# Spreading per-head inverse softmax sums by TensorE instead of by a broadcast load

## What was changed

The inverse sums of a batch are loaded as 16 rows, one per head, in one transfer for each kind. A constant matrix of ones and zeros is added to the constants of the third set, which are loaded in this stage. TensorE multiplies it with the 16 rows and so writes the sums, spread over 128 partitions, into the PSUM banks that the projection of the same kind fills afterwards. VectorE multiplies the outputs by them, reading PSUM. GpSimd's multiplication is gone. The first spreading waits for the constants.

```diff
+        own = np.zeros((P, KC * P))
+        own[np.arange(HID) // HD, np.arange(HID)] = 1.0
+        put("own_head", own)
...
-    N_LOAD, N_IN = 2 * KC, 3
+    N_LOAD, N_IN = KC + 1, 3
...
+        inv = [[t.sb(f"g_inv{p}{kind}", [H, S]) for kind in range(2)] for p in range(N_IN)]
...
                         sp.dma_start(oT[q][kind][:, c, :], heads[:, 0:HD, :]).then_inc(loaded[q][kind], 16)
-                        sp.dma_start(sums[q][kind][:, c, :],
-                                     inv_dram[kind][b * H + c * (P // HD):b * H + (c + 1) * (P // HD), :]
-                                     .unsqueeze(1).broadcast_to([P // HD, HD, S])).then_inc(loaded[q][kind], 16)
+                    sp.dma_start(inv[q][kind][:, :], inv_dram[kind][b * H:(b + 1) * H, :]).then_inc(loaded[q][kind], 16)
...
-            def scale(b, kind):
-                pool.wait_ge(loaded[b % N_IN][kind], 16 * N_LOAD * (b // N_IN + 1))
-                nc.gpsimd.tensor_tensor(oT[b % N_IN][kind][:, :, :], oT[b % N_IN][kind][:, :, :],
-                                        sums[b % N_IN][kind][:, :, :], ALU.mult).then_inc(scaled, 1)
...
-                if b + PAR < B:
-                    scale(b + PAR, FFN)
                 if b:
                     inv_std(b - 1, 1)
                     shift_of(b - 1)
-                if b + PAR < B:
-                    scale(b + PAR, ATTN)
...
+            def spread_sums(b, kind):
+                if b and kind == FFN:
+                    pe.wait_ge(by_gate, b)
+                if b and kind == ATTN:
+                    pe.wait_ge(gated, b)
+                pe.wait_ge(norm_in, 16 * N_NORM)
+                pe.wait_ge(loaded[b % N_IN][kind], 16 * N_LOAD * (b // N_IN + 1))
+                at = cst_cols2["own_head"][0]
+                for c in range(KC):
+                    last = nc.tensor.matmul(ps[:, (2 if kind == ATTN else 0) + c, :], cst2[0:H, at + c * P:at + (c + 1) * P],
+                                            inv[b % N_IN][kind][:, :], start=True, stop=True)
+                last.then_inc(sums_spread, 1)
...
+            spread_sums(0, FFN)
+            spread_sums(0, ATTN)
             project_ffn(0)
             project_attn(0)
             for b in range(B + 2):
                 if b + 1 < B:
+                    spread_sums(b + 1, FFN)
+                    spread_sums(b + 1, ATTN)
                     project_ffn(b + 1)
...
+            def scale(b):
+                for n, kind in enumerate((FFN, ATTN)):
+                    o = oT[b % N_IN][kind]
+                    dve.wait_ge(loaded[b % N_IN][kind], 16 * N_LOAD * (b // N_IN + 1))
+                    dve.wait_ge(sums_spread, 2 * b + n + 1)
+                    nc.vector.tensor_tensor(o[:, :, :], ps[:, (2 if kind == ATTN else 0):(4 if kind == ATTN else 2), :], o[:, :, :], ALU.mult).then_inc(scaled, 1)
...
+            scale(0)
             for b in range(B + 2):
                 if b < B:
                     gate(b)
                 if 1 <= b <= B:
                     first_moments(b - 1)
+                if b + 1 < B:
+                    scale(b + 1)
                 if b >= 2:
                     choose(b - 2)
```

More of the change, by code:

```diff
@@ L886, in gate_layer0 @@
         x, x1 = ([t.sb(f"g_{n}{p}", [P, NBLK, HID]) for p in range(PAR)] for n in ("x", "x1"))
-        oT, sums = ([[t.sb(f"g_{n}{p}{kind}", [P, KC, S]) for kind in range(2)] for p in range(N_IN)] for n in ("oT", "sum"))
+        oT = [[t.sb(f"g_oT{p}{kind}", [P, KC, S]) for kind in range(2)] for p in range(N_IN)]
+        inv = [[t.sb(f"g_inv{p}{kind}", [H, S]) for kind in range(2)] for p in range(N_IN)]
         last_sums = t.sb("g_last_sums", [P, 2, S * H // P])
@@ L910, in gate_layer0 @@
         ends_tile, diagonal, ones = t.sb("g_ends_tile", [NTILE, 2]), t.sb("g_diagonal", [NTILE, 2 * NTILE]), t.sb("g_ones", [NTILE, P])
+        sums_spread = t.sem("g_sums_spread")
         sums_in, inverted, inverse_out = (t.sem("g_" + n) for n in ("sums_in", "inverted", "inverse_out"))
@@ L1036, in shift_of @@
                 nc.gpsimd.tensor_scalar(shift[:, :], shift[:, :], -1.0, None, ALU.mult).then_inc(pool_step, 1)
-            for b in range(PAR):
-                for kind in (FFN, ATTN):
-                    scale(b, kind)
             for b in range(B + 1):
@@ L1108, in score @@
                 last.then_inc(score_ready, 1)
+            def spread_sums(b, kind):
[10 more added lines that the diff above has]
+                last.then_inc(sums_spread, 1)
             def project_ffn(b):
                 pe.wait_ge(scaled, 2 * b + 1)
-                if b:
-                    pe.wait_ge(by_gate, b)
                 project(b, FFN, y_projected)
@@ L1117, in project_attn @@
                 pe.wait_ge(scaled, 2 * b + 2)
-                if b:
-                    pe.wait_ge(gated, b)
                 project(b, ATTN, s_projected)
+            spread_sums(0, FFN)
+            spread_sums(0, ATTN)
             project_ffn(0)
```

## The program it belongs to

```python
def attend(q, k, v):                      # for _L0_attn_ref and _L0_ffn_ref alike
    scores = einsum('bqhd,bkhd->bhqk', q, k) * scale
    probs = softmax(where(causal, scores, -big), axis=-1)
    return einsum('bhqk,bkhd->bqhd', probs, v).reshape(b, s, HID)

xn = _layernorm(x)
s = attend(...) @ w_o                     # _L0_attn_ref
g = _silu(attend(...) @ Wp)               # _L0_ffn_ref
x = x + s * g
xn = _layernorm(x)                        # then layer 1 on xn
s = _L1_attn_ref(xn, ...)
g = _silu(_L1_ffn_ref(xn, ...))           # normalises again, picks one of 64 tiles per token, splines
x = x + s * g
```

## The kernel as it stood

| what | value |
|---|---|
| median of 3 runs | 2788.39 us (2787.04 to 2791.76) |
| the profiled execution | 2795.08 us, its span 2793.0 us |
| TensorE busy | 2509.4 us (90%) |
| VectorE busy | 1964.8 us (70%) |
| ScalarE busy | 1582.3 us (57%) |
| GpSimd busy | 748.2 us (27%) |
| first and last use of the scaled outputs in the gate stage | 947.8 and 1106.8 us |

### Its profile

How to read it: one execution, slowest core, us unless ns; L and a number is a source line. 1 busy time by engine, 2 the same in 40 slices (tenths; PEclk the granted TensorE clock), 3 DMA queues, 4 the chain that set the end, 5 groups by cost and what they waited for, 6 DMA issues and landing times.

```text
span 2793.0 us, 50068 instructions
## 1 busy us (share of the span) xinstructions
PE 2509.4 (90%) x17700; PEld 1874.4 (67%) x17700; DVE 1964.8 (70%) x6385; ACT 1582.3 (57%) x2877; POOL 748.2 (27%) x875
## 2 busy tenths in 40 slices
PE   4886997999999566599999999999999999999997
PEld 2443332333333255378888889999999999999997
DVE  3443875777777259678888887677676767777775
ACT  2554675777777323356556555555555655555553
POOL 4876464511212264111111111111111111111111
PEclk9987998999999888599999999999999999999999
DMA  2566555533332366411121211101101012010100
GB/s 81 174 207 172 167 187 160 185 110 110 110 109 73 79 229 236 180 42 41 43 82 46 88 61 31 37 28 59 49 23 41 24 40 69 22 43 22 41 13 10
DMA packets 142933, 246.03 MB, mean 88 GB/s; under 512 B 29792, under 2 KB 102624, under 8 KB 137568
## 3 DMA queue, kind: packets, MB, share of 16 engines
q1 hardware_dynamic: 128736, 215.02, 24.2%
q0 software_dynamic: 13952, 27.82, 3.1%
HBM read 158.13 MB, written 84.62 MB: 87 GB/s over the span
## 4 chain that ended last, share of the span: by engine, by line
PE 47%; DVE 7%; ACT 2%; issue 2%; DMA 0%; POOL 0%; SPq 0%; DVEq 0%; POOLq 0%
PE ps L1594 11%; PE ps L1687 7%; PE ps L1670 6%; PE ps L1658 6%; PE ps L1580 6%; PE ps L1647 4%; PE ps L1629 2%; PE ps L1616 2%; PE ps L1677 2%; PE ps L1638 2%; DVE m_delta L1922 1%; DVE m_mem L1931 1%; ACT m_eq L1770 0%; DVE m_sk L1877 0%; DVE m_rowmax L1886 0%
## 5 line engine op out<-in xcount | busy, mean ns | idle before, releaser
L855 DVE CUSTOM_DVE_ANT_0 a_masked<-ps,a_behind 128x128 bf16<-128x128 f32 (+3 forms) x1024 | 449.5, 487 | 129.8 <-PE ps L749 128.6
L1594 PE MATMUL ps<-m_xT,m_wqk 128*128 128x512 f32 x1536 | 422.4, 411 | 11.5 <-DVE m_own L2096 10.3
L837 ACT ACTIVATE a_p<-ps 128x1024 f32<-128x1024 f32 (+2 forms) x384 | 331.4, 881 | 174.5 <-PE ps L774 172.9
L1546 POOL TENSOR_TENSOR m_pr<-m_near,m_prec 128x512 f32<-128x512 f32 x128 | 133.4, 1042 | 807.3 <-DVE m_prec L1896 807.3
L1798 ACT ACTIVATE m_am<-ps,m_rd 64x128 f32<-64x128 f32 x896 | 262.7, 356 | 91.4 <-DVE m_rd L1917 88.9
L1594 PEld LDWEIGHTS ps<-m_xT,m_wqk 128*128 128x128 f32 x1536 | 271.5, 190 | 58.9 <-DVE m_own L2096 10.6
L749 PE MATMUL ps<-a_k,a_q 96*128 96x128 bf16 (+3 forms) x1024 | 232.2, 308 | 53.8 <-DVE a_rowmax L855 24.5
L1670 PEld LDWEIGHTS ps<-m_delta,m_kn 128*128 128x128 f32 x1792 | 236.3, 191 | 41.0 <-DVE m_delta L1922 12.7
L1670 PE MATMUL ps<-m_delta,m_kn 128*128 128x129 f32 x1792 | 242.0, 277 | 16.8 <-ACT m_am L1798 12.9
L1931 DVE TENSOR_TENSOR m_mem<-m_mem,ps 128x258 f32<-128x258 f32 x448 | 184.1, 423 | 97.0 <-PE ps L1670 91.0
L1658 PE MATMUL ps<-m_mem,m_sg 128*128 128x129 f32 x1792 | 240.0, 276 | 12.6 <-DVE m_mem L1931 12.4
(11 more groups left out here) (247 smaller groups left out, 4555.6 us busy)
## 6 DMA issues: line engine op xcount, KB each, us to landing
m_xT<-xt_dram SPq DMA_DIRECT2D x32, 1024.0 KB, 5.2
parts<-p_part SPq DMA_DIRECT2D x192, 128.0 KB, 2.4
a_q<-parts SPq DMA_DIRECT2D x64, 192.0 KB
a_k<-parts SPq DMA_DIRECT2D x64, 192.0 KB
values<-p_v SPq DMA_DIRECT2D x16, 544.0 KB
a_v<-values SPq DMA_DIRECT2D x64, 136.0 KB
outs<-a_o POOLq DMA_DIRECT2D x256, 34.0 KB, 2.4
a_q<-parts SPq DMA_DIRECT2D x64, 128.0 KB
```

Of the source, the lines that this page charges most:

```text
L837: nc.scalar.activation(pt[u % 2][:, h0:h0 + n, START[k]:START[k + 1]], src, ACT.Exp, scale=float(HD) ** -0.5).then_inc(exp_done, 1)
L855: last = nc.vector.tensor_tensor_reduce(masked[:, to:to + wide], ps[:, 4 + at % 2, h * wide:(h + 1) * wide], behind[:, S - wide:S], 1.0, - ...
L1594: last = nc.tensor.matmul(ps[:, bank, :], weights, x, start=(c == 0 and n == 0), stop=(c == KC - 1 and n == 2))
```

## Measured

The edit cost 0.51% of the run time.

With the change the kernel takes 2806.3 us (median of 6 runs, 2800.74 to 2811.99), against 2788.26 us (2784.82 to 2797.23) for the kernel before. The ratio on record is 1.0051, with a 95% interval from 1.0032 to 1.0069: slower, by about 14 us.

The account below looks back on a forecast made before the run. VectorE was to pace the gate stage from the fourth batch; earlier, loads, GpSimd and low-clock TensorE. About 3 us gained early, 2.5 us lost late, up to 1 us in each of three batches: about +1.5 us, 2790 us (2780 to 2798).

Parts of the forecast that it names:

- TensorE's added work: Gate stage: spreading in two-pass f32 chunks of 512 columns, 3.5 us a batch, fitting beside VectorE's work at full clock.
- the steady batches: Gate stage, pipelined batches: VectorE sets the pace almost without a gap; up to 1 us lost in each of three.
- The late batch without GpSimd scaling: One late gate-stage batch where GpSimd had nothing to scale: VectorE's added multiplications are a pure loss of 2.5 us.
- The exchange on VectorE: Gate stage, pipelined batches: VectorE regains about 2.9 us, pays 2.5 us for two multiplications out of PSUM; nearly even.
- The start: Gate stage's early batches: first gate about 7 us later, waiting for constants; about 3 us gained by the fourth batch.
- The slower rival: Gate stage: low-clock TensorE, spreading 7 us a batch, VectorE waiting 2 to 3 us in five batches: 2800 us; no own chance.

## Looking back

### Why the prediction was wrong

The main cause of the loss: spreading the inverse sums put eight f32 passes of TensorE for each batch into a queue that had about 2 us to spare, at a place where the granted clock was low. They took 6.2 us a batch (granted clock 0.59), and TensorE in place of VectorE set the pace, at 23.7 us an iteration against 20.2 us. With the passes halved, by a one-pass format for the sums, the kernel took 2789.1 us; with all eight passes, but four useless f32 products put into TensorE's wait ahead of them, the granted clock over the passes was 0.91 to 0.95 and the kernel took 2791.8 us; the changed kernel took 2806.3 us and the kernel before 2788 to 2792 us.

- **TensorE's added work was said to take 3.5 us and to fit beside VectorE's moments, at full clock.** This step failed. The duration at full clock came out (3.69 us in two early batches), the clock did not: 6.0 to 6.6 us in the batches from the fourth on, 6.16 us in a late one. The timeline before already showed it: the projection at the same place, just behind the scoring of the lookup, took 6.2 to 6.5 us in four of five batches, and the other projection mostly 3.62 us. The price of an operation should have been read at its own place in the queue. That 3.5 us fits the early batches is in part luck: the 443 ns for a pass are the mean of a group that mixes four widths, and its passes over 512 columns took 619 ns each, overlapping.
- **VectorE was taken to set the pace in the steady batches, so that at most 1 us each was lost.** It did in the kernel before (19.0 of 20.2 us busy). With the change this failed too: each of the three batches lost 3.5 us. Leaving VectorE's multiplications out changed nothing (2807.4 us, iteration still 23.7 us). Leaving the spreading out and keeping VectorE's two operations gave 2781.8 us.
- **The late batch without GpSimd scaling was to lose 2.5 us.** It lost 6.0 us (17.7 to 23.7 us): 2.9 us of it remain when the spreading is left out (20.6 us an iteration), and the other 3.1 us go with the spreading.
- **The exchange on VectorE was right.** The normalising fell from 3.34 to 1.38 us and the penalty from 1.21 to 0.28 us, 2.9 us together as said; the two multiplications took 1.23 and 1.22 us. Without the spreading an iteration takes 20.6 us, about the 20.2 us of before. The Trainium skill, "SBUF — State Buffer", section "SBUF: two separate sides", says that VectorE and GpSimd share a pair of SBUF ports by an exclusive lock: where a VectorE instruction runs in a two-port mode, or has two inputs in SBUF, the one that starts first blocks the other for its whole instruction. The rows agree: the slowed penalty began 1.3 us into GpSimd's multiplication of 2.36 us and ended 0.15 us after it. Which mode VectorE's instructions ran in, no run here shows.
- **The start was to lose 7 us at the first gate and to be 3 us ahead by the fourth batch.** The direction held, the 7 us did not. The first gate came 2.8 us later, the third 4.3 us earlier and the fourth 2.1 us earlier. With fewer transfers issued ahead of them the constants were issued 10.4 us into the stage in place of 13.5 us, and TensorE began 4.1 us after that; before, they took 10.2 us to land.
- **The slower rival was TensorE at the low clock, with 7 us of spreading and VectorE waiting 2 to 3 us in each of five batches, 2800 us.** This is near to what happened, at 2806.3 us; all outcomes slower by over 0.2% together had a chance of 0.22, which was too small. The spreading took 6.0 to 6.6 us, and VectorE's waits were 4.2 us an iteration: the first projection is issued behind both spreadings, so the lookup and the turning of x come later as well, and VectorE waits a second time for them.

The sum from the rows: 2.1 us ahead at the fourth batch, then 3 x 3.5 us and 6.0 us behind, 14.4 us; the stage grew by 14.3 us.

One thing is open. With one pass in place of two, or with the useless products, the stage is 4 to 5 us shorter than before (208.2 and 209.2 us against 213.3 us), but the kernel is only level with it. In the profiles of these two runs the time from the end of the stage to the last instruction is 1633.8 and 1634.9 us, against 1632.2 us in the one profile of the kernel before; in the other profiles, with the change or a part of it, it is 1634.6 to 1635.9 us. What takes these microseconds was not tried.

### What to carry to other kernels

Before work is moved to an engine with idle time, follow that engine's queue once around the loop and add up its own work and the answers that it waits for: TensorE was 74% busy here (14.95 of 20.2 us), and with 3.3 us of such answers it had 2 us left, so 6 us more made it the pace. Price the added instructions from a neighbour at the same place in the queue, not from a mean over other places. Where long f32 products run at the low clock, what stands right ahead of them, or the number of passes, can matter more than what the other engines save: here the four useless products were worth 3.2 us an iteration, the halved passes 3.1 us.

### What the hardware showed that was not expected

In the steady batches the granted clock over the spreading was 0.57 to 0.60, mostly the 1.2 GHz level; TensorE had waited 1.7 us for ScalarE just before and then worked 1.3 us on narrow products (72 columns). Filling that wait with four products of 256 f32 columns raised it to 0.91 to 0.95 at the same place, so useless work shortened the loop by 3.2 us.

The same wait and the same narrow products do not always lead to the low level. The first row is a projection of the kernel before that stood right behind them, the second a spreading of the changed kernel (columns: stretch, its length, PE busy, weight loads busy, granted clock, DMA share, GB/s):

```profile
1032.40:1036.30 3.90, 3.72 (x16) 2.96 (x16) 1.00 0.76 271
...
1048.20:1054.60 6.40, 6.32 (x8) 2.16 (x8) 0.57 0.71 236
```

Ahead of the wait TensorE had done the same in both, a projection of 3.62 us and a turning of 1.04 us. Yet the one ran at 1.00 and the other at 0.57. What decides between the two, no run here shows.

The spreading uses only 16 of 128 rows of TensorE, and that makes it no cheaper: at the high clock a pass over 512 columns took 0.46 us (3.69 us for 8), twice the 0.23 us of a projection pass over 256 columns with all 128 rows (3.72 us for 16 in an early batch).
